# One written-out order of pieces for every engine of a fused decoder layer

### What is the reference?

```python
x = layernorm(x + self_attention(x))   # 16 heads: q, k of 64, v and gate of 128 columns
    # q, k, v normalised to length 1; attn = relu(1 - r*(1 - q k^T))**2
    # out = tanh_norm(attn @ v) * tanh(silu(gate)) * exp(ls_hws); then out @ Wo
x = layernorm(x + cross_attention(x, ctx, ctx))  # softmax over the last axis, 8 heads
    # each head takes 32 of the 256 positions and attends over the 512 features
x = layernorm(x + ffn(x))              # weights packed as 4-bit floats with group scales
    # gate, up = x @ w_gu.T (I = 1408); y = (silu(gate)*up) @ w_down.T; y / rms(y)
```

### Which lines change?

The loops and plans that ordered the pieces are gone. Each engine's program is a written-out list of calls, in an order that differs from the one before in most stretches. Besides the order:

- In step 0 each projection is summed by slices of 128 input features. All six sums are open at once, in six banks, so a slice's products can be made when that slice of the weights is ready. Before, each sum ran over all slices before the next one began.
- Gate-up's packed words and decoded weights lie in two halves. The first half has regions of its own and is loaded before the last attention weights. Chunks 0 to 4 are decoded ahead of VectorE's work on the last scores of step 7 and chunk 5 soon after, where before chunks 0 to 2 were decoded in step 7 and the rest among the slots of the cross-attention.
- ScalarE makes all rounded weights of the cross-attention, where VectorE made those of the last of four units. VectorE makes all copies of the transposed outputs, where ScalarE made those of one step.
- The output projection is ordered by row tile and head, and its waits are per row tile. The stacking of x for the cross-attention is released by head pairs.

```diff
-                     gate=8192, scores=16384, out=8192, out_t=4096, ctx=8192, stacks=16384)
+                     gate=8192, scores=16384, out=8192, out_t=4096, ctx=8192, stacks=16384,
+                     early=11264)
...
+    def first_bank(kind, t):
+
+        return (pp, sim, y)[kind][t]
+
+    def chunk_bank(s, kind, t):
+        return first_bank(kind, t) if s == 0 else pp[t]
 
...
+        def project_slice(kind, t, kt):
+
+            pe.wait_ge(s_xT, t + 1)
+            pe.wait_ge(s_wlo, STAGE_NO["w", 0, kt, int(kind < 2)] + 1)
+            for n, (a, c) in enumerate(PASSES):
+                ins = nc.tensor.matmul(first_bank(kind, t)[:], xT[a][:, kt, t * P:(t + 1) * P],
+                                       w[0][:, c, kt, kind * 512:(kind + 1) * 512],
+                                       start=(kt == 0 and n == 0), stop=(kt == KT - 1 and n == 2))
+            if kt == KT - 1:
+                ins.then_inc(s_pp, 1)
+
...
-            if kind == 0:
-                after(pe, s_silu, TT * (s - 1) + t + 1)
+            if kind == 0 and s == 1:
+                pe.wait_ge(s_raw, t + 1)
+                pe.wait_ge(s_klo, t + 1)
+            elif kind == 0:
...
-        self.gu_pk = mem.view("stage", [P, KT, words], I32)
-        self.dn_pk = mem.view("out", [P, J, down_words], I32)
-        self.gu_words = mem.view("stage", [P, KT, I], U16)
-        self.dn_words = mem.view("out", [P, J, D // 2], U16)
+        AHEAD = self.AHEAD = KT // 2
+
+        self.gu_pk = [mem.view(region, [P, AHEAD, words], I32) for region in ("ctx", "stage")]
+        self.dn_pk = mem.view("w0", [P, J, down_words], I32, at=2 * 2 * AHEAD * I)
+        self.gu_words = [mem.view(region, [P, AHEAD, I], U16) for region in ("ctx", "stage")]
+        self.dn_words = mem.view("w0", [P, J, D // 2], U16, at=2 * 2 * AHEAD * I)
         self.gu_scale = mem.sb("gu_scale", [P, 2, J, KT])
         self.gu_sc = mem.view("scores", [P, 2 * J * P], F16)[0:KT]
         self.dn_scale = mem.view("wo", [P, J, D], F16)
-        self.w_gu = mem.view("w0", [P, 2, KT, I], F16)
...
+        def load_gate_up(part):
+            if part == 0:
+                fw.after_ctx(sp)
+            else:
+                sp.wait_ge(s_wlo, len(ALL_STAGES))
+            fw.load_gate_up(sp, part)
...
-            if u == ON_SCALAR:
-                copy_oT(u, 0)
...
-                if u < ROUNDED_BY_VECTOR:
-                    nc.scalar.activation(w_hi[:, ring(h, lt), :], scoreT[j % 2][:], ACT.Exp, scale=SCALE)
+                nc.scalar.activation(w_hi[:, ring(h, lt), :], scoreT[j % 2][:], ACT.Exp, scale=SCALE)
...
-        def weights_high(u, j):
-            h, lt = tile(j)
-            dve.wait_ge(s_exp, SLOTS * u + j + 1)
-            nc.vector.tensor_copy(w_hi[:, ring(h, lt), :], wgt[:, h % 2, lt, :]).then_inc(s_whi, 1)
...
-EARLY_CHUNKS = 3
-CHUNKS_AT = [25, 31, 32, 39, 41, 46, 55, 58, 63, 68, 72]
-STAGE_AT = [0, 1, 3, 5]
...
-DECODE_VECTOR = {7: {1: [(0, 0)], 2: [(1, 0)], 3: [(2, 0)]}}
...
+            self_load_x(0); self_load_weights(0); self_load_ls(); self_load_weights(1); self_load_weights(2)
+            self_load_weights(3); cross_load_gamma(); self_load_weights(4); self_load_weights(5)
+            self_load_scales(); self_load_weights(6); self_load_weights(7); self_load_x(1)
+            self_load_weights(8); self_load_weights(10); self_load_weights(11); self_load_weights(9)
+            self_load_weights(12); self_load_weights(13); self_load_weights(14); self_load_weights(15)
+            self_load_weights(16); self_load_weights(17); self_load_weights(18); self_load_weights(19)
...
+            self_transpose_x(0, 0); self_broadcast_ls(); self_transpose_x(0, 1); self_project_slice(2, 0, 0)
+            self_project_slice(2, 1, 0); self_project_slice(0, 0, 0); self_project_slice(1, 1, 0)
+            self_project_slice(0, 1, 0); self_project_slice(1, 0, 0); self_project_slice(2, 0, 1)
+            self_project_slice(0, 1, 1); self_project_slice(1, 1, 1); self_project_slice(2, 1, 1)
+            self_project_slice(0, 0, 1); self_project_slice(1, 0, 1); self_project_slice(0, 1, 2)
+            self_project_slice(2, 0, 2); self_project_slice(2, 1, 2); self_project_slice(0, 0, 2)
+            self_project_slice(1, 0, 2); self_project_slice(1, 1, 2); self_project_slice(0, 0, 3)
+            self_project_slice(0, 1, 3); self_project_slice(1, 0, 3); cross_weigh(3, 8)
+            self_project_slice(1, 1, 3); self_project_slice(2, 0, 3); self_project_slice(2, 1, 3)
+            self_transpose_x(1, 0); self_transpose_scales(); self_transpose_x(1, 1)
+            self_transpose_qk(0, 0, False); self_transpose_qk(0, 1, False); self_project(1, 0, 0)
+            self_scores(0, 0); self_project(1, 0, 1); self_project(1, 1, 0); self_scores(0, 1)
+            self_aggregate(0, 0); self_project(1, 1, 1); self_project(1, 2, 0); self_aggregate(0, 1)
...
+            self_project_out(5, 0, 2); self_project_out(5, 0, 3); self_project_out(5, 1, 3)
+            self_aggregate(6, 1); self_transpose_qk(7, 0, True); self_project(7, 2, 0); self_project(7, 2, 1)
+            self_transpose_qk(7, 1, True); self_scores(7, 0); self_scores(7, 1); self_aggregate(7, 0)
+            self_transpose_o(6, 0, True, None); cross_scores(0, 0); cross_scores(0, 1)
+            self_transpose_o(6, 1, True, None); cross_scores(0, 2); cross_scores(0, 3); cross_scores(0, 4)
+            self_project_out(6, 0, 0); cross_scores(0, 5); cross_scores(0, 6); self_aggregate(7, 1)
+            cross_scores(0, 7); cross_scores(0, 8); self_project_out(6, 1, 0); self_project_out(6, 0, 1)
+            cross_scores(0, 9); self_project_out(6, 0, 2); cross_scores(0, 10); self_project_out(6, 0, 3)
...
+            self_x_low(0, 0); self_split(0); self_x_low(0, 1); self_split(1); self_factors(); self_split(2)
+            self_split(3); self_split(4); self_split(5); self_split(6); self_split(7); self_sum_squares(0, 0)
+            self_keys_low(0, 0); self_sum_squares(0, 1); self_sum_squares(0, 2); self_norm_queries(0, 0)
+            self_x_low(1, 0); self_keys_low(0, 1); self_norm_queries(0, 1); self_x_low(1, 1)
...
+            self_residual(3); self_aggregate_norm(4, 1); self_copy_qkT(5, 1); fw.decode(dve, 0, 0)
+            self_sum_squares(6, 0); self_aggregate_scale(4, 1); self_split(41); self_keys_low(6, 0)
+            self_output(4, 1); self_keys_low(6, 1); self_sum_squares(6, 1); self_norm_queries(6, 0)
+            self_copy_oT(4, 0); self_norm_queries(6, 1); self_split(42); self_sum_squares(6, 2)
+            self_split(43); fw.decode(dve, 1, 0); self_sum_squares(6, 3); self_aggregate_sums(5, 0)
+            self_copy_oT(4, 1); self_aggregate_norm(5, 0); self_aggregate_scale(5, 0); self_output(5, 0)
+            self_copy_qkT(6, 0); self_aggregate_sums(5, 1); self_copy_qkT(6, 1); self_aggregate_norm(5, 1)
+            fw.decode(dve, 2, 0); self_aggregate_scale(5, 1); self_keys_low(7, 0); self_sum_squares(7, 0)
+            self_split(44); self_keys_low(7, 1); self_output(5, 1); self_copy_oT(5, 0); self_sum_squares(7, 1)
+            self_split(45); self_split(46); self_sum_squares(7, 2); self_split(47); self_copy_oT(5, 1)
+            self_aggregate_sums(6, 0); self_norm_queries(7, 0); self_aggregate_norm(6, 0)
+            fw.decode(dve, 3, 0); fw.decode(dve, 4, 0); self_aggregate_scale(6, 0); self_norm_queries(7, 1)
+            self_sum_squares(7, 3); self_residual(5); self_aggregate_sums(6, 1); self_copy_qkT(7, 0)
+            self_row_variance(0); self_copy_qkT(7, 1); self_aggregate_norm(6, 1); self_output(6, 0)
+            self_aggregate_scale(6, 1); self_layernorm(0); fw.decode(dve, 5, 0); self_output(6, 1)
+            self_aggregate_sums(7, 0); cross_maximum(0, 0); cross_maximum(0, 1); cross_maximum(0, 2)
+            cross_maximum(0, 3); self_aggregate_norm(7, 0); cross_maximum(0, 4); self_aggregate_scale(7, 0)
+            cross_maximum(0, 5); cross_maximum(0, 6); self_output(7, 0); cross_maximum(0, 7)
+            self_aggregate_sums(7, 1); cross_maximum(0, 8); cross_maximum(0, 9); self_aggregate_norm(7, 1)
+            self_aggregate_scale(7, 1); cross_maximum(0, 10); cross_maximum(0, 11); self_output(7, 1)
```

More of the change, by code:

```diff
@@ L278, in stage_pieces, with sync @@
         ]
-    def sync(sp, asides):
+    def sync(sp):
         def load_x(b):
             sp.dma_start(xs[:, b], x[b].rearrange("(t p) d -> p t d", p=P)).then_inc(s_xin[b], 16)
[L284 to L309, removed]
@@ new lines, in tensor, with broadcast_ls, transpose_scales @@
+    def tensor(pe):
+        def broadcast_ls():
+            pe.wait_ge(s_cst, 1)
+            pe.wait_ge(s_ls, 32)
+            nc.tensor.matmul(mem.banks[6][:, 0:2 * H], ones, ls, start=True, stop=True).then_inc(s_lsb, 1)
+        def transpose_scales():
+            pe.wait_ge(fw.s_id16, 1)
+            pe.wait_ge(s_els, 1)
+            fw.transpose_scales(pe, mem.banks[6])
+        def transpose_x(b, t):
+            if b == 0 and t == 0:
```

(67 more changed lines are left out.)

1147 lines of the change are left out of this document (563 added, 584 removed).

### What did one profiled run look like?

How to read it: one execution, slowest core, us unless ns; L and a number is a source line. 1 busy time by engine, 2 the same in 40 slices (tenths; PEclk the granted TensorE clock), 3 DMA queues, 4 the chain that set the end, 5 groups by cost and what they waited for, 6 DMA issues and landing times.

```text
span 483.9 us, 7384 instructions; the slowest of 8 cores (479.8 to 483.9 us)
## 1 busy us (share of the span) xinstructions
PE 403.7 (83%) x2448; PEld 219.8 (45%) x2448; DVE 348.3 (72%) x732; ACT 290.0 (60%) x622; POOL 220.2 (46%) x248
## 2 busy tenths in 40 slices
PE   1589996999999999999966683598797888999871
PEld 1134553555555455555644230134243545767440
DVE  0756577788778966757664679488899386878973
ACT  1665967668496764748362114286687677667561
POOL 9033336333343443434340205153686775757762
PEclk9998998999999999999985896799898999999997
DMA  7644232441404312005001000151000000000001
GB/s 175 208 141 109 67 107 78 132 121 28 136 35 152 81 64 76 1 6 114 1 14 50 3 0 1 51 150 47 1 0 2 0 1 1 1 1 0 24 24 43
DMA packets 15666, 27.20 MB, mean 56 GB/s; under 512 B 2824, under 2 KB 7304, under 8 KB 15500
## 3 DMA queue, kind: packets, MB, share of 16 engines
q1 hardware_dynamic: 15628, 26.72, 19.3%
HBM read 22.50 MB, written 1.05 MB: 49 GB/s over the span
## 4 chain that ended last, share of the span: by engine, by line
PE 51%; DVE 27%; ACT 7%; issue 6%; POOL 5%; DMA 3%; SPq 0%; POOLq 0%; ACTq 0%; DVEq 0%
PE bank L333 19%; PE bank L413 6%; PE bank L378 5%; PE bank L1679 4%; DVE c_mx L1483 3%; DVE r_w L697 3%; PE bank L1690 3%; PE bank L1286 3%; PE bank L1259 2%; PE bank L364 2%; DVE r_w L1039 2%; DMA r_out<-in_ls_hws 2%; PE bank L398 2%; DVE r_w L1048 1%; PE bank L1277 1%
## 5 line engine op out<-in xcount | busy, mean ns | idle before, releaser
L333 PE MATMUL bank<-r_w,r_x_parts 128*128 128x512 f16 x576 | 138.2, 391 | 4.8 <-DVE r_w L697 4.8
L333 PEld LDWEIGHTS bank<-r_w,r_x_parts 128*128 128x128 f16 x576 | 55.4, 100 | 70.2 <-issue 8.2
L1456 POOL TENSOR_TENSOR r_v<-r_scores,r_v 128x512 f16<-128x512 f32 x32 | 40.7, 1281 | 38.0 <-ACT r_scores L1380 29.1
L1483 DVE TENSOR_REDUCE c_mx<-bank 128x1 f32<-128x512 f32 x64 | 41.4, 682 | 17.5 <-PE bank L1259 17.1
L1679 PE MATMUL bank<-r_ctx,r_w 128*128 128x256 f16 x352 | 45.6, 272 | 7.0 <-DVE r_wo L1850 4.1
L413 PE MATMUL bank<-r_wo,r_out_t 128*128 128x512 f16 x192 | 45.6, 387 | 0.8 <-DVE r_out_t L716 0.8
L697 DVE SCALAR_TENSOR_TENSOR r_w<-r_stage,r_w 128x256 f16<-128x256 f32 x64 | 35.1, 604 | 14.9 <-ACT r_w L489 14.9
L1679 PEld LDWEIGHTS bank<-r_ctx,r_w 128*128 128x128 f16 x352 | 33.1, 98 | 24.5 <-issue 10.3
L633 POOL TENSOR_TENSOR a_rno<-a_ssq,a_neg_half 128x8 f32<-128x8 f32 x16 | 26.2, 1640 | 38.0 <-DVE a_ssq L725 37.6
L1380 ACT ACTIVATE r_scores<-bank 128x512 f32<-128x512 f32 x64 | 37.1, 594 | 8.6 <-PE bank L1277 8.2
L652 POOL TENSOR_TENSOR a_ari<-a_ass,a_neg_half 128x4 f32<-128x4 f32 x16 | 18.5, 1153 | 49.1 <-DVE a_ass L755 49.1
(11 more groups left out here) (170 smaller groups left out, 830.1 us busy)
## 6 DMA issues: line engine op xcount, KB each, us to landing
r_stage<-in_w_qg SPq DMA_DIRECT2D x16, 384.0 KB, 3.7
r_stage<-in_w_kv SPq DMA_DIRECT2D x16, 384.0 KB, 4.0
r_stage<-in_w_o SPq DMA_DIRECT2D x16, 256.0 KB, 2.8
r_stacks<-r_ctx SPq DMA_DIRECT2D x48, 32.0 KB, 1.9
r_stage<-in_gate_up_packed SPq DMA_DIRECT2D x2, 704.0 KB, 7.6
r_wo<-in_down_scales SPq DMA_DIRECT2D x1, 1408.0 KB, 13.7
xs<-in_x SPq DMA_DIRECT2D x2, 512.0 KB, 7.4
r_ctx<-in_ctx SPq DMA_DIRECT2D x4, 256.0 KB, 5.0
```

The lines of the kernel that those rows point to most:

```text
L333: ins = nc.tensor.matmul(pp[t][:], xT[a][:, kt, b * T + t * P:b * T + (t + 1) * P], w[k % 2][:, c, kt, kind * 512:(kind + 1) * 512], start ...
L1456: nc.gpsimd.tensor_tensor(w_lo[:, n, :], wgt[:, h % 2, lt, :], w_hi[:, n, :], ALU.subtract).then_inc(s_wlo, 1)
L1483: nc.vector.tensor_reduce(mx[:, u % 2, j:j + 1], score[j % 2][:], AXX, ALU.max, negate=True).then_inc(s_mx, 1)
```

### How long did it take before?

| | |
|---|---|
| median of 3 runs | 494.97 us (484.97 to 525.82) |
| the profiled execution | 485.64 us |
| its span on the core shown | 483.9 us |
| TensorE matmul busy | 403.7 us, 83% of the span |
| VectorE busy | 348.3 us, 72% |
| ScalarE busy | 290.0 us, 60% |
| GpSimd busy | 220.2 us, 46% |
| by engine in the chain that ended last | TensorE 51%, VectorE 27%, ScalarE 7% |

### What was expected?

TensorE was taken to bound the self-attention in full flow, with about 80 us idle at start, passage and tail. Savings of 5 + 7 + 1 = 13 us off 485 us gave 472 us, range 457 to 488 us.

### What happened to the run time?

The kernel now needs 7.1% less time.

The changed kernel took 451.25 us (median of 4 executions, 450.19 to 453.54), and its ratio to the kernel before is 0.9291, with a 95% interval of 0.9243 to 0.934. The 490.31 us median of before beside it holds executions of 494.97 and 525.82 us, slow ones that the ratio leaves out; the other two took 485 us. The profiled execution took 450.54 us, with a span of 448.8 us on its slowest core.

What follows compares the result with a forecast made beforehand.

Steps and rivals of the forecast that it cites:

- The start: First 60 us, TensorE 19 us idle: first-sum products run between weight arrivals instead of behind the last slice; 5 us off.
- The passage from 240 to 300 us: Into the cross-attention, TensorE 21 us idle: two or three decode chunks move ahead, scores and output projections interleave finer; 7 us.
- Everything behind it: After the passage: only VectorE's eight casts less in the last unit and the tail counted, together 1 to 2 us.
- The tail: End of the kernel: a chain of scaling, hidden values and down products that no order shortens much.
- TensorE in full flow: Self-attention in full flow: TensorE sets the time there and an order can give nothing.
- The strongest way to the other side: Full stretch: fixed order fits latencies badly, TensorE stands 1 us more in each of fifteen places; 487 us; slower at 0.10.

### Why was the prediction wrong?

The prediction said faster, 472 us with 457 to 488 us as its range, and gave it the most weight. The direction was right. The kernel took 451.25 us, and 427 us where no core had a stretch of lowered clock in the self-attention: the gain was 34 us, and 58 us in undisturbed executions, where 13 were counted. That the first time lies only 21 us from the forecast is luck: 45 us of gain that were not counted and 24 us lost to that stretch, not counted either, stand against each other.

**The main cause.** The order and the decoding ahead keep TensorE at work behind the self-attention. Before, VectorE was the busier engine there: busy for 54.85 of the 66 us between the last output projection and the last cross score, while TensorE was busy for 48.27, waited 12.2 us for row maxima and had a mean granted clock of 0.87. In the changed kernel that work takes 48 us, of which TensorE is busy for 45.3; the wait is 1.1 us and the clock 1.00. With the old order put back from the end of the self-attention on and nothing else, the part from the last output projection to the last down product took 170.9 us instead of 147.1. With five chunks of gate-up decoded at their old places alone, the kernel took 438.9 us beside 427.0.

**The start, where products were to run between the arrivals of the weights, counted as 5 us.** The mechanism was right and the size was off. TensorE waits for the low parts of the weights in 9.3 us of the start when each first sum runs over all slices before the next begins, and in 1.2 us when all six are made slice by slice. With whole first sums put back alone the kernel took 439.0 us beside 427.0 on the same chip, so the term is 12 us. I had counted only work that could move in front of the last slice; all six sums overlap with their loads.

**The passage from 240 to 300 us, counted as 7 us for chunks that leave it and a finer order.** The time from the last projection to the last output projection fell from 46.7 to 34.6 us, 12 us. With the old order and queue of loads put back up to there, and whole first sums, it is 42.3 us, so the order carries 8 of the 12; the other 4 stay when all orders are undone and belong to the small pieces of the change (rounding on ScalarE, waits per row tile, stacking by head pairs). The chunks were looked for in the wrong place. The kernel before decodes chunks 3 to 7 from 294 to 328 us, behind the passage, in 1.6 to 3.9 us each where about 3 us were counted. Four of them moved ahead, to 221 to 262 us, and when five are put back alone the output projections still end at 264.5 us: their 12 us arise behind the passage.

**Everything behind it, counted as 1 to 2 us. This is the step that failed.** The prediction put the 80 us of TensorE's idle time in the start, the passage and the tail, and took the cross-attention and feed-forward between 300 and 470 us as given. The windows of before had it: from 300 to 420 us TensorE was idle for 19.4 of 120 us, and the clock was 0.91 in the first half. From the last output projection to the last down product the kernel before needed 182.0 us and the changed one 147.1, 35 us less. On the slowest core of each profile TensorE's idle time there fell from 29.9 to 3.8 us, and its busy time for the same work from 151.1 to 143.2 us. So the idle time itself, which the sum put at nothing, is 26 us, and about 8 us more are matmuls that took longer: behind the gaps of the kernel before 15 us of matmul time ran at a granted clock of 0.5, and none in the changed kernel (median core).

**The tail, taken as a chain that no order shortens.** This held: from the last gate-up sum to the last down product it was 7.5 us before and 7.8 us after.

**TensorE in full flow, where an order can give nothing.** This held: from the end of the first sums to the last projection it was 198.3 us before and 201.8 us after.

**The strongest way to the other side, a fixed order that fits the real latencies badly.** It did not come. Behind the first 60 us the longest single wait of TensorE that the undisturbed changed kernel shows is 2.1 us, and its nine largest groups of waits come to 9.3 us.

**What no term had, and what takes 25 us back.** In the first runs of the change nearly all cores ran at a granted clock of 0.8125 for some 160 us of the self-attention. In one execution of the same program two cores with that stretch spanned 447.4 and 449.0 us and the six others 420.8 to 423.8 us; the projections' matmuls took 436 ns against 379 ns. So 451 us is the changed kernel with this stretch, and 427 us without it. The Trainium skill (TensorE: Matmul & The Clock Gate, in Part 1) tells of a peak-current limiter that takes a whole die to 13/16 of the clock when at least three of its cores run dense matmuls, and holds it while the load lasts. By that rule the trace agrees on the level, since 13/16 is 0.8125. By it the stretch, and with it about 451 us, would come in every execution. The trace disagrees on the extent: in one execution a pair of cores had it and the other pair of the same die had not, and the clock was back at 1.00 at 205 us though TensorE was then busy for 55.75 of the next 60 us on core 4. In the first profile of the change, where all eight cores had it, it began at 19 to 21 us on cores 0, 1, 6 and 7 and at 46 to 47 us on the four others, and ended on each of them 159 to 160 us after it began.

What brings the stretch is open. It is no fixed property of the changed order: the kernels with five chunks decoded at their old places, or with the old order put back behind the self-attention, have the same self-attention almost to its end, and none of their 12 executions on two chips had it (mean clocks of 0.94 or more on every core). By the mean clocks of the cores the changed kernel had it in all 4 of its first executions, in 5 of 6 on a second chip and in 1 of 4 on a third, where two cores had lower clocks still. Chance from execution to execution has a part and the chip seems to have one, and whether the denser work raises the chance was not told apart: on the second chip the only other kernels were the one with all orders undone, which had none in 4, and the kernel before, which had four cores at mean clocks of 0.79 to 0.82 in one execution of 7, of 534.38 us.

The sum of undisturbed executions is then 427.0 us; plus 12.0 with whole first sums, 439.0; plus 22.8 with the old order and the old decoding up to the end of the self-attention too, 461.8; plus 16.8 with the old order behind it too, 478.6; and 6 us more to the 485 of before. By the slowest core the order behind the self-attention is worth 28 us while everything else is as changed and 17 when the rest is undone too (25 and 16 by the last down product of the median core). So the parts help each other. That an order can feed TensorE only where VectorE has time to serve it is the likely reason, and it was not tested with the decoding alone.

### What carries over to other kernels?

Take the idle time of the bounding engine in every stretch of the span, until the parts add up to the whole; here 26 us lay in a stretch that had been taken as given, and slower matmuls behind its gaps added 8. The longest line in a list of waits is less than this: it showed 12 us. When two engines alternate as the limit, move preparatory work of the one into the stretch where the other is full, and interleave the rest. Before comparing kernels from different sets of runs, run the changed kernel again beside its variants and read the clock of every core, since here one program took 426 or 450 us.

### What did the runs show of the hardware?

A granted clock of 0.8125 came as one unbroken stretch of 162 us, from 43 to 205 us on both cores of a pair, with the matmul of 128x512 at 436 ns against 379 ns at 1.00. On the other six cores of that execution the clock was 1.00 through the same work. Pairs changed from execution to execution, by the mean clocks: cores 4 and 5 in three, 2 and 3 in one, 0 and 1 in one. In the profile where all cores had it, it lasted 159 to 160 us on each, broken on four of them by a stretch at 0.5, whether it began at 20 or at 47 us.

The second thing is what comes with gaps. The kernel before had a mean granted clock of 0.87 from 289 to 355 us with 17.7 of 66 us idle, and the changed kernel 1.00 over the same work with 2.7 of 48 us idle. The records of the kernel before hold eight to eleven stretches at 0.5, the level of 1.2 GHz, a core, behind its gaps; undisturbed, the changed kernel has three or four: one after its first sums, one or two at the passage and one at the end. Cores of one execution differ in this: with the old order put back behind the self-attention, core 5 had 17.0 us at 0.5 in the 57 us from 265 us on and waited 11.0 us for row maxima, and core 0 had 10.2 us and waited 9.0 us.
